# Two passes of an associative attention layer in one block program, with key blocks of both passes alternating

### What does this kernel compute?

```python
q = l2norm((x @ Wq + bq).reshape(B, S, NH, HD))       # NH = 16 heads of HD = 8
k = l2norm((x @ Wk + bk).reshape(B, S, NH, HD))
v = (x @ Wv + bv).reshape(B, S, NH, HD)
state = q
for _ in range(2):
    sim = jnp.einsum('bqhd,bkhd->bqhk', state, k)
    att = softmax(sim, axis=-1)
    state = jnp.einsum('bqhk,bkhd->bqhd', att, v)
out = residual + state.reshape(B, S, H) @ Wo + bo
```

### What was edited?

`program` calls the new function `hopfield` in place of the two calls of `attention`. It runs 40 slots, numbered by a batch c of 0 to 9 and a quad g of 0 to 3. In slot (c, g) the first pass works on batch c (while c < 8) and the second on batch c - 2 (from c = 2). Slots of c = 2 to 7 hold both, and their 8 blocks of keys alternate between the passes. The maxima are made two slots ahead as before, now two tiles per block of keys where a slot holds both passes. Score tiles, `pr` tiles and tiles of maxima are shared by the passes; each has an output tile of its own while both run. Slots of c = 3 to 6 are a hardware loop, the others are written out.

```diff
+def hopfield(nc, name, v, q_stack, k_stack, wt, spread, state_parts):
+    RING, LEAD, LAG = 4, 2, 2 * QUADS
...
+        qs = [[sc.sb(f"qs{k}{i}", [P, 2, S], BF16) for i in range(RING)] for k in range(2)]
+        ks = [[sc.sb(f"ks{k}{i}", [P, 2, S], BF16) for i in range(RING)] for k in range(2)]
+        vq = [sc.sb(f"vq{i}", [P, NT, 4, ONES]) for i in range(4)]
+        pr = [sc.sb(f"pr{i}", [P, 2, S]) for i in range(4)]
...
+        s_ps = [sc.ps(f"s{i}", [P, 2, S]) for i in range(2)]
+        o_ps = [sc.ps(f"o{i}", [P, S]) for i in range(2)]
+        m_ps = [sc.ps(f"m{i}", [P, S]) for i in range(2)]
...
+        def kinds(c):
+            return [k for k in (SECOND, FIRST) if not fixed(c) or (c >= 2 if k == SECOND else c < B)]
+        def pairs(c):
+            return [(k, kb) for kb in range(NT) for k in kinds(c)]
...
+        def chunks(eng, body):
+            for c in range(3):
+                for g in range(QUADS):
+                    body(c, g)
+            with eng.Fori(0, 4) as turns:
+                for g in range(QUADS):
+                    body(turns + 3, g)
+            for c in range(7, B + 2):
+                for g in range(QUADS):
+                    body(c, g)
...
+            @block.scalar
+                def slot(c, g):
+                    for p in range(len(pairs(c))):
+                        for p2 in range(2):
+                            act.wait_ge(scored, units(c, g) + 2 * p + p2 + 1)
...
+                            act.activation(pr[2 * (p % 2) + p2][:, :, :], s_ps[p2][:, :, :], ACT.Exp, scale=1.0)\
+                               .then_inc(exped, 1)
...
+            @block.tensor
+                def slot(c, g):
+                    n = len(pairs(c))
+                    each = TURN // n
+                    taken = range(each) if has_tops(c, g) else ()
+                    for p in range(n):
+                        for p2 in range(2):
+                            if p + 1 < n:
+                                scores(c, g, p + 1, p2)
+                            elif not (fixed(c) and QUADS * c + g + 1 == LAST):
+                                scores(*following(c, g), 0, p2)
+                            if p == 0 and p2 == 0 and has_tops(c, g, 1):
+                                turn(c, g)
+                            for m in taken[p2:p2 + 1]:
+                                maximum(c, g, each * p + m)
+                        product(c, g, p)
+                        for m in taken[2:]:
+                            maximum(c, g, each * p + m)
...
+            @block.vector
+                def slot(c, g):
...
+                    if has_tops(c, g, 1):
+                        turned(c, g)
+                    for n in range(TURN):
+                        if has_tops(c, g):
+                            maximum(c, g, n)
+                        if n == 0 and split:
+                            divide(*old, SECOND)
+                        if n == 1 and started:
+                            to_tokens(*old, tail)
+                        if n == 3 and started:
+                            invert(*old, tail)
+                        if n == 4 and started:
+                            divide(*old, tail)
+                        if n == 6 and not g and started:
+                            to_features(old[0], tail)
+                        if n == 7 and not g and started and tail == FIRST:
+                            to_parts(old[0])
+                        if n == 10 and not g and split:
+                            to_features(old[0], SECOND)
+                        if len(kinds(c)) == 2:
+                            if n == 14:
+                                to_tokens(c, g, SECOND)
+                            if n == 15:
+                                invert(c, g, SECOND)
...
-            attention(nc, "h1", v, stacks[0], stacks[1], 1.0, state_parts=state_parts)
-
             spread = st.sb("spread", [P, B, S])
-            attention(nc, "h2", v, None, stacks[1], 1.0, wt=wt_a, shifted=True, spread=spread,
-                      q_parts=state_parts, no_shift=stacks[0])
+            hopfield(nc, "h", v, stacks[0], stacks[1], wt_a, spread, state_parts)
```

More of the change, by code:

```diff
@@ L375, in _, with fixed, following, units @@
                 batch(B - 1, False)
+def hopfield(nc, name, v, q_stack, k_stack, wt, spread, state_parts):
+    RING, LEAD, LAG = 4, 2, 2 * QUADS
+    ONES = 32
+    SECOND, FIRST = 1, 0
+    LAST = NQ + LAG
+    with Scope(nc, name) as sc:
+        qs = [[sc.sb(f"qs{k}{i}", [P, 2, S], BF16) for i in range(RING)] for k in range(2)]
+        ks = [[sc.sb(f"ks{k}{i}", [P, 2, S], BF16) for i in range(RING)] for k in range(2)]
+        vq = [sc.sb(f"vq{i}", [P, NT, 4, ONES]) for i in range(4)]
+        pr = [sc.sb(f"pr{i}", [P, 2, S]) for i in range(4)]
+        tok, rden = sc.sb("tok", [P, S // 32, 32]), sc.sb("rden", [P, S // 32, 1])
+        tokn = [sc.sb(f"tokn{k}", [P, S // 32, 32]) for k in range(2)]
+        feat, rest, part = sc.sb("feat", [P, S]), sc.sb("rest", [P, S]), sc.sb("part", [P, 3, S], BF16)
+        feat2, gone = sc.sb("feat2", [P, S]), sc.sem("gone")
+        top = [sc.sb(f"top{i}", [P, 2, 2, NT]) for i in range(2)]
+        topt = [sc.sb(f"topt{i}", [4 * NT, P], BF16) for i in range(2)]
+        s_ps = [sc.ps(f"s{i}", [P, 2, S]) for i in range(2)]
+        o_ps = [sc.ps(f"o{i}", [P, S]) for i in range(2)]
+        m_ps = [sc.ps(f"m{i}", [P, S]) for i in range(2)]
+        ld = [[sc.sem(f"loaded{k}{i}") for i in range(RING)] for k in range(2)]
+        sh = [sc.sem(f"shift{i}") for i in range(2)]
+        set_up, cleared, scored, exped, weighed, valued = (sc.sem(n) for n in "set_up cleared scored exped weighed valued".split())
+        m_done, m_read, kept = (sc.sem(n) for n in "m_done m_read kept".split())
+        NM = Steps(sc.sem("norm"), "tok rden scale", ahead=0)
+        FM = [Steps(sc.sem("features"), "feat p0 rest p1 p2", ahead=0), Steps(sc.sem("features2"), "feat", ahead=0)]
+        ident = PACK_A.of(wt, "ident")
+        LOADS = (4, 4 + 2 * BLK)
+        TOPS = [(j, qt) for j in range(4) for qt in range(NT)]
+        TURN = len(TOPS)
+        def fixed(c):
+            return isinstance(c, int)
+        def kinds(c):
+            return [k for k in (SECOND, FIRST) if not fixed(c) or (c >= 2 if k == SECOND else c < B)]
+        def pairs(c):
+            return [(k, kb) for kb in range(NT) for k in kinds(c)]
+        def following(c, g, n=1):
+            return (c + 1, g + n - QUADS) if g + n >= QUADS else (c, g + n)
+        def units(c, g):
+            if not fixed(c):
+                return 64 * c + (16 * g - 64)
+            t = QUADS * c + g
+            return 8 * t + 8 * (min(max(t, LAG), NQ) - LAG)
+        def products(c, g, k):
+            if not fixed(c):
+                return 32 * c + (8 * g - 32 + (8 if k == FIRST else 7))
+            return units(c, g) // 2 + len(pairs(c)) - (1 if k == SECOND and FIRST in kinds(c) else 0)
+        def order(c, g, k):
+            if not fixed(c):
+                return 8 * c + (2 * g - 8 + (1 if k == FIRST else 0))
+            t = QUADS * c + g
+            return t + min(max(t, LAG), NQ) - LAG + (1 if k == FIRST and SECOND in kinds(c) else 0)
+        def parity(g, c, k):
+            both = len(kinds(c)) == 2
+            return (2 * g + (1 if k == FIRST else 0)) % 4 if both else g % 4
+        def o_of(g, c, k):
+            return o_ps[k] if len(kinds(c)) == 2 else o_ps[(g + 1) % 2]
+        def has_tops(c, g, back=0):
+            return not fixed(c) or LAG <= QUADS * c + g + LEAD - back < LAG + NQ
+        def tops(c, g):
+            return (c - 2, g + LEAD) if g + LEAD < QUADS else (c - 1, g + LEAD - QUADS)
+        def use(q, n):
+            return (TURN + 1) * (QUADS * q[0] + q[1]) + n
+        def chunks(eng, body):
[8 more added lines that the diff above has]
+                    body(c, g)
+        with nc.Block() as block:
+            @block.sync
+            def _(sp):
+                def load(k, b, g):
+                    dq, dk, done = qs[k][g], ks[k][g], ld[k][g]
+                    i = b * QUADS + g
+                    for par in range(2):
+                        low = TILE * par
+                        if k == FIRST:
+                            sp.dma_start(dq[low:low + ROWS + 1, :, :],
+                                         q_stack[bass.ds(2 * i, 2), par, :, :].rearrange("hp r t -> r hp t")).then_inc(done, 16)
+                        else:
+                            sp.dma_start(dq[low + ROWS:low + ROWS + 1, :, :],
+                                         q_stack[bass.ds(2 * i, 2), par, ROWS:ROWS + 1, :].rearrange("hp r t -> r hp t"))\
+                              .then_inc(done, 16)
+                        sp.dma_start(dk[low:low + ROWS, :, :],
+                                     k_stack[bass.ds(2 * i, 2), par, :, :].rearrange("hp r t -> r hp t")).then_inc(done, 16)
+                        for blk in range(BLK if k == SECOND else 0):
```

(200 more changed lines are left out.)

### What did one profiled run look like?

The page is one execution under the profiler, slowest core; times in us unless marked ns, Lnnn a source line. Parts: engine busy times, 40 slices in busy tenths (PEclk is TensorE's granted clock), DMA queues, the critical chain, the costliest instruction groups (busy, mean ns, idle before and its releaser), DMA issues. The chain is left out here.

```text
span 3162.5 us, 46973 instructions
## 1 busy us (share of the span) xinstructions
PE 2213.1 (70%) x11418; PEld 784.0 (25%) x11418; DVE 2087.1 (66%) x3795; ACT 1286.1 (41%) x1683; POOL 815.9 (26%) x1111
## 2 busy tenths in 40 slices
PE   4388869888876699996223667676766579999622
PEld 2221112222213233334121111111123223233412
DVE  6512236888868577775725888989854757667572
ACT  6569943555543155551002333333313325445100
POOL 2200000000003133332022666666631313223202
PEclk8699977999987799995565777777778789689556
DMA  4312200111104211112020000000000411111203
GB/s 138 100 56 68 62 25 21 37 34 37 34 17 109 71 40 47 42 37 83 0 97 0 1 1 0 0 0 0 0 1 22 128 41 43 34 42 37 83 0 97
DMA packets 131969, 133.35 MB, mean 42 GB/s; under 512 B 18240, under 2 KB 120768, under 8 KB 131648
## 3 DMA queue, kind: packets, MB, share of 16 engines
q1 hardware_dynamic: 130624, 129.95, 13.9%
q0 software_dynamic: 1280, 2.62, 0.3%
HBM read 68.80 MB, written 57.02 MB: 40 GB/s over the span
## 5 line engine op out<-in xcount | busy, mean ns | idle before, releaser
L558 ACT ACTIVATE h_pr<-h_s 128x1024 f32<-128x1024 f32 x512 | 492.4, 1023 | 284.2 <-PE h_s L604 280.9
L687 DVE TENSOR_REDUCE layer_attn_top<-layer_attn_m 128x1 f32<-128x384 f32 (+3 forms) x768 | 452.5, 594 | 180.2 <-PE layer_attn_m L583 167.1
L558 ACT ACTIVATE layer_attn_pr<-layer_attn_s 128x1024 f32<-128x1024 f32 (+3 forms) x512 | 349.2, 703 | 372.2 <-PE layer_attn_s L604 369.0
L1958 POOL TENSOR_TENSOR all_v<-ss_st,ss_c_sb 128x512 f32<-128x512 f32 x256 | 345.3, 1351 | 214.2 <-DVE ss_st L1895 212.9
L687 DVE TENSOR_REDUCE h_top<-h_m 128x1 f32<-128x512 f32 x512 | 325.1, 678 | 87.5 <-PE h_m L579 86.9
L542 POOL TENSOR_SCALAR_AFFINE_SELECT layer_attn_pr<-layer_attn_pr 128x256 f32<-128x256 f32 x512 | 208.0, 407 | 528.4 <-ACT layer_attn_pr L558 526.6
L579 PE MATMUL layer_attn_m<-layer_attn_ks,layer_attn_qs 64*128 64x128 bf16 (+3 forms) x1024 | 280.5, 315 | 48.9 <-DMA layer_attn_ks<-stack_k 48.9
L1895 DVE TENSOR_TENSOR_SCAN ss_st<-ss_decay,ss_u 128x512 f32<-128x512 f32 x256 | 309.4, 1209 | 0.0
L604 PE MATMUL h_s<-h_qs,h_ks 64*128 64x512 bf16 x1024 | 253.8, 386 | 29.3 <-ACT h_pr L558 21.2
L616 PE MATMUL h_o<-h_pr,h_vq 128*32 128x512 f32 x2048 | 273.6, 606 | 0.9 <-ACT h_pr L558 0.9
L1663 PE MATMUL ss_u<-ss_stack,ss_spread 96*128 96x512 bf16 x256 | 117.3, 471 | 177.9 <-DVE ss_st L1895 177.8
(11 more groups left out here) (345 smaller groups left out, 3057.8 us busy)
## 6 DMA issues: line engine op xcount, KB each, us to landing
layer_attn_qs<-stack_q SPq DMA_DIRECT2D x128, 98.0 KB
h_ks<-stack_k SPq DMA_DIRECT2D x128, 96.0 KB
stack_q<-layer_prep_q_part SPq DMA_DIRECT2D x96, 128.0 KB, 2.3
stack_k<-layer_prep_k_part SPq DMA_DIRECT2D x96, 128.0 KB, 2.3
layer_attn_ks<-stack_k SPq DMA_DIRECT2D x128, 96.0 KB
expert_planes<-layer_experts_in_zeros SPq DMA_DIRECT2D x16, 512.0 KB, 2.9
h_qs<-stack_q SPq DMA_DIRECT2D x64, 98.0 KB
stack_q<-hp_q_part SPq DMA_DIRECT2D x48, 128.0 KB, 2.3
```

The costliest lines, as they stand in the source:

```text
L558: act.activation(pr[n % 4][:, :, 0:S - lo], s_ps[n % 2][:, :, 0:S - lo], ACT.Exp, scale=scale)\
L687: dve.tensor_reduce(to, m, AX.X, ALU.max, negate=True).then_inc(m_read, 1)
L1958: pool.tensor_tensor(hc[j % HC], st[j % STATES][:, :], c_sb[f][:, :], ALU.mult)\
```

### How long did it take before?

| what | before |
|---|---|
| time, median of 3 runs | 3134.16 us (3133.6 to 3139.27) |
| the profiled execution's own time | 3164.26 us |
| its span in the trace | 3162.5 us |
| PE, DVE, ACT, POOL busy, share of the span | 70%, 66%, 41%, 26% |
| DMA, mean over the span | 42 GB/s |

### What was expected?

ScalarE was taken as nearly the limit where both passes run; slot terms of 48, 28, 3, 408, 81 and 16 us make 584 us against 740 us, 156 us off, for 2979 us; predicted 2980 us, between 2958 and 3025 us.

### Faster or slower?

New time over old: 0.9491, so faster.

| what | before | after |
|---|---|---|
| time, median | 3135.32 us (4 runs, 3133.6 to 3139.27) | 2977.58 us (4 runs, 2965.12 to 2985.11) |
| ratio to before, 95% interval | | 0.9491 (0.9455 to 0.9527) |
| the profiled execution's own time | 3164.26 us | 2985.11 us |
| its span | 3162.5 us | 2983.4 us |
| PE, DVE, ACT, POOL busy, share of the span | 70%, 66%, 41%, 26% | 71%, 70%, 43%, 27% |

The kernel is 157.7 us faster. The row of the score matmuls answers to the earlier trace rows: they now start between 176.6 and 754.1 us, 577.5 us in all where they took 736.3 us.

What follows compares the result with a forecast made beforehand.

Steps and rivals of the forecast that it cites:

- Six slots of the first pass: Start of the layer, first pass running alone: 8 us a slot, 48 us.
- Two slots with maxima and a wait for the first state: Before both passes run together: 14 us each, 28 us, plus 3 us for the first state's trip through memory.
- The 24 double slots: Slots holding both passes: 17.0 us each, 408 us, including small stalls where VectorE's transposes hold up the maxima.
- The last eight: Second pass alone: 6 slots at 13.5 us, 81 us, and the last 2, without maxima, 16 us.
- Setup before the first score: Work ahead of the layer's first score: should be as long as before.
- ScalarE nearly the limit: In slots with both passes, 16 exponentials at about 1.0 us need 16 us; with small stalls, 17.0 us a slot.
- TensorE's 18.9 us of busy time: In slots with both passes, 6.9 + 12.0 us busy, said to count fill time that back-to-back matmuls hide.
- The size of the hole: Between the two passes before the change: 42 us without exponentials, clock at 0.50, expected to go altogether.
- The rival: In-order TensorE adds both passes' waits: 22 to 24 us per slot with both, 752 us layer, 3146 us; slower 0.03.
- The clock: Between the passes, granted clock at 0.50; the half-clock lead-in was expected to go altogether.

### Why was the prediction right, and in which step it was wrong?

The forecast was 2980 us; the median is 2977.58 us. It is 157.7 us under the kernel before, and 156 us were forecast (3134.16 less 156 is 2978, not the 2979 that was written). The total is close in part by luck: one reason was wrong and several terms missed in opposite directions.

**Main cause.** The gain has two halves, which the run with the passes one after the other in one program separates (3056.46 us). One half, 78.9 us in the timed medians and 87.3 us in the layer's scores, is the overlay: 24 quads of the first pass at 7.6 us and 24 of the second at 13.2 us, 20.8 us together, became 24 double slots, in which both passes run, of 17.0 us. The layer's figure is the firmer one, since the four runs of the changed kernel alone spread over 20 us. The other half is 78.4 us in the medians. Of it 71.5 us come from the hole between the two calls, in which ScalarE ran nothing for 78.8 us, and 6.7 us, in the traces, from the first score, which starts at 176.5 us in place of 183.2 us.

**The sum, term by term.** Six slots of the first pass at 8.0 us, 48 us: they took 7.6 us each once the pipeline ran, 47.4 us with its start. Two slots with maxima and a wait for the first state, 31 us: they took 24.4 us (11.4 and 13.0), with 0.2 us of waiting for that state. The 24 double slots at 17.0 us, 408 us: 409.1 us. The last eight, 97 us: 99.6 us to the end of the last product, the first two of them 15.8 and 15.0 us in place of 13.5. Together that is 580.5 us, where 584 us were forecast. Setup before the first score was taken to be as long as before: it was 6.6 us shorter, most of it because the warm-up matmuls no longer wait for VectorE's fills.

**The step that failed: "ScalarE nearly the limit".** The double slot was put at 17.0 us because 16 exponentials at about 1.0 us make 16 us, and TensorE's 18.9 us of busy time was put aside as pipelined. The number came out, the reason did not. ScalarE's own need is less than 16 us: where it is the limit, in the slots of the first pass alone, 8 exponentials take 7.6 us, so 16 take 15.2 us. With the second pass's exponentials at half width, ScalarE's busy time fell from 92 to 72 of 100 us and the double slots stayed at 407.1 against 409.1 us in all. With VectorE's reductions cut from 683 to 420 ns they fell by 12.4 us only. What is left is TensorE, busy 97.7 of 100 us. Its timeline in the changed kernel shows one block of keys of one pass, with two score tiles, two tiles of maxima and one product:

```profile
443.50 0.39 PE L623 MATMUL h_s<-h_qs,h_ks 64*128 64x512 bf16 x2
443.52 0.10 PEld L600 LDWEIGHTS h_m<-h_ks,h_qs 64*128 64x128 bf16 x1
443.73 0.38 PE L600 MATMUL h_m<-h_ks,h_qs 64*128 64x512 bf16 x1
443.93 0.10 PEld L623 LDWEIGHTS h_s<-h_qs,h_ks 64*128 64x128 bf16 x2 [0.32 <-ACT h_pr L584]
443.93 0.39 PE L623 MATMUL h_s<-h_qs,h_ks 64*128 64x512 bf16 x2
444.01 0.09 PEld L600 LDWEIGHTS h_m<-h_ks,h_qs 64*128 64x128 bf16 x1
444.15 1.29 DVE L677 TENSOR_REDUCE h_top<-h_m 128x1 f32<-128x512 f32 x2 [0.58 <-PE h_m L600]
444.17 0.38 PE L600 MATMUL h_m<-h_ks,h_qs 64*128 64x512 bf16 x1
444.47 0.16 PEld L636 LDWEIGHTS h_o<-h_pr,h_vq 128*32 128x32 f32 x8 [0.36 <-issue]
444.47 1.06 PE L636 MATMUL h_o<-h_pr,h_vq 128*32 128x512 f32 x8
445.46 0.10 PEld L623 LDWEIGHTS h_s<-h_qs,h_ks 64*128 64x128 bf16 x2 [0.84 <-ACT h_pr L584]
```

Scores and maxima take 0.97 us (443.50 to 444.47) and the product 0.99 us (to 445.46), 1.96 us a block. The blocks around it start 1.96 to 2.07 us apart, with the exponentials at half width too, so that eight are about 16.1 us. The block with the transposed maxima takes 2.4 to 2.6 us, which makes plain slots of 16.4 to 17.0 us, and a batch's end fills one to 18.0 us. In place of TensorE's share this start-to-start time should have been counted. By starts ScalarE (15.2 us) and TensorE (16.4 us) stand so close together that the wrong one, with its exponentials rounded up and stalls added, gave the right sum. That TensorE sets the slot is found by ruling out the two others and from its busy share; no run made its work lighter.

**The size of the hole was read wrong.** The prediction spoke of 42 us without an exponential, of 8.0 us a quad in the first pass and of 14.0 us in the second. All came from windows with round edges: the window to 440 us held 11.6 us of idle ScalarE, since the last exponential ended at 428.4 us, and the window from 482 us held 25 us more of it. In the kernel before a first-pass quad took 7.65 us, a second-pass quad 13.2 to 13.3 us, and the hole was 78.8 us. The total was not hurt, because it was formed as 740 us less the new layer and not from the hole; but the split of the gain would have come out wrong, with most of it given to the overlay.

**The rival.** The way to the other side was that TensorE, going in order, adds the waits of the passes, 22 to 24 us a double slot. This did not happen: the slots took 17.0 us. Putting all maxima beside the second pass's blocks brought part of it back: waits for VectorE of 40.6 us in 200 us in place of 3.4 us, 18.1 us a slot, 3004.49 us.

**The clock.** In the kernel before, the granted clock stood at 0.50, its lower level of 1.2 GHz, through the lead-in of the second pass. In the changed kernel 19.1 us of warm-up matmuls begin at 157.6 us; the granted clock was 0.91 from 160 to 165 us, and 1.00, the level of 2.4 GHz, from there through nearly all of the layer. The Trainium skill, "TensorE: Matmul & The Clock Gate", section "What's actually happening", says that the throttled clock is the default and activity releases it. The low clock in the idle gap (0.50 from 440 to 452 us) agrees; the lead-in does not bear it out as simply, since TensorE was busy there 29.7 of 30 us (452 to 482 us), with single maxima and fillers of zeros, and the clock stayed at 0.50. How much of the hole was the clock's alone was not measured.

**Left open.** Whether the passes have to alternate block by block, or whole quads would do with the maxima spread as now, was not tried. The halves were split with the slots written out, which may hide some 4 us of the overlay.

### What carries over to other kernels?

Two stages with different limiting engines can be laid over each other when one can lag the other; estimate the joint pitch from each engine's start-to-start times in the timeline, not from busy shares, and check all three engines, for here TensorE (16.4 to 17.0 us) and ScalarE (15.2 us) were not far apart. Count also what a call pays before its pipeline runs: here setup, loads and the unaccompanied maxima were nearly half of the gain, and that half came without any overlay. Place a window's edges at the first and last instruction of a pass before a rate is taken from it.

### What did the hardware show that had not been expected?

A short stall of TensorE can cost more than itself. Where the last first-pass batch ends and only the second pass goes on, VectorE works through the split into three parts (0.41, 0.69, 0.43 and 0.69 us) ahead of the next maxima. TensorE stops for it, and after that the granted clock falls. The windows of the kernel after around it, in the columns of the windows of the kernel before:

```profile
655.00:665.00 10.00, 8.82 (x56) 1.87 (x52) 8.74 (x19) 7.61 (x9) 0.59 (x2) 1.00 0.10 26
665.00:670.00 5.00, 2.82 (x16) 0.74 (x16) 4.90 (x9) 1.39 (x3) 0.00 (x0) 0.95 0.22 79
670.00:680.00 10.00, 9.31 (x33) 1.38 (x30) 6.21 (x12) 3.69 (x4) 0.29 (x1) 0.51 0.23 68
680.00:690.00 10.00, 8.26 (x50) 1.88 (x49) 8.38 (x16) 6.88 (x7) 0.29 (x1) 1.00 0.12 35
```

TensorE was busy 2.8 of the 5 us from 665 us, and for the next 10 us the granted clock was 0.51; a product took 1.94 us in place of 1.06. The two slots there took 15.8 and 15.0 us in place of 13.0 us, 4.8 us together, and TensorE had stood idle for 2.2 us of them in the stretch from 665 us. In the four variants of the changed kernel the clock fell at the same place as well: TensorE was busy for 2.7 to 3.5 of 5 us there, and then the granted clock was 0.51 to 0.57 for 3.4 to 10 us. No run took the stall away to see whether the clock then stays.

The stages behind the layer, the same code in all kernels, took 2207.5 to 2243.0 us in the six traces. A single run of a kernel of this length says little under 1%; the span of one tile's rows says more.
